# Differential attention and routed experts: the upper half of an fp32 row maximum as its first bf16 part

### Which function is being tuned?

```python
xn = _layernorm(x)                       # x: 4 x 512 x 256, fp32
# attention: 16 heads, two sets of q, k (head size 8), v of head size 16
q1, k1, q2, k2, v = jnp.split(xn @ Wqkv, [C, 2 * C, 3 * C, 4 * C], axis=-1)
A1 = _causal_sdpa(q1, k1, v)             # softmax(q k^T / sqrt(8), causal) v
A2 = _causal_sdpa(q2, k2, v)
diff = A1 - lam * A2
diff = (1.0 - LAMBDA_INIT) * diff / jnp.sqrt(jnp.mean(diff * diff, -1, keepdims=True) + EPS)
attn = diff.reshape(Bx, Tx, Cfull) @ Wproj
# experts: 8, the two best per token, three layers each (gelu, gelu, linear)
gate = jax.nn.softmax(xn @ Wg + bg); topv, topi = jax.lax.top_k(gate, 2)
out = x + attn + sum_over_top2(topv * expert(xn))
```

### What was edited?

The maxima are written into every other row of a wider buffer. The first bf16 part is no longer made by an instruction: it is a strided 16-bit view of the upper half of each fp32 word, which is the maximum cut off, not rounded, to bf16. The second part, the maximum less the first, is written into the upper halves of the words of the row beside it, and the transpose reads both through the same strided view. The cast, its semaphore and VectorE's wait for it are gone.

```diff
-        mx = sb("mx", [P, 2, 2, 2, KB], F32)
-
-        mparts = sb("mparts", [P, 2, 2, 2, 2, KB], BF16)
+        mx = sb("mx", [P, 2, 2, 2, 2 * KB], F32)
+        mparts = mx[:, :, :, :, :].rearrange("p r s q n -> p (r s q n)").bitcast(BF16).rearrange(
+            "p (r s q n w) -> p r s q n w", r=2, s=2, q=2, w=2)[:, :, :, :, :, 1]
...
-                dve.tensor_reduce(mx[:, r % 2, :, c0:c0 + heads, t], src, X, ALU.max
+                top = mx[:, r % 2, :, 0, :].rearrange("p s (c t) -> p s c t", c=2)
+                dve.tensor_reduce(top[:, :, c0:c0 + heads, t], src, X, ALU.max
                                   ).then_inc(s_read, 1)
...
-                m, mp = mx[:, r % 2], mparts[:, r % 2]
+                mp = mparts[:, r % 2]
                 dve.wait_ge(s_read, NG * (4 * i + r + 1) + 2)
-                dve.tensor_copy(mp[:, :, 0], m).then_inc(mx_step, 1)
-                dve.wait_ge(mx_step, 4 * i + r + 1)
-                dve.tensor_tensor(mp[:, :, 1], m, mp[:, :, 0], ALU.subtract).then_inc(mp_ready, 1)
+                dve.tensor_tensor(mp[:, :, 1], mx[:, r % 2, :, 0, :], mp[:, :, 0], ALU.subtract
+                                  ).then_inc(mp_ready, 1)
...
-                pe.transpose(max_out, mparts[:, r % 2].rearrange("p s q c t -> p (s q c t)"), identb[:, :]
+                pe.transpose(max_out, mparts[:, r % 2].rearrange("p s q n -> p (s q n)"), identb[:, :]
                              ).then_inc(max_ps, 1)
```

More of the change, by code:

```diff
@@ L287, in build @@
         s_read = sem("s_read")
-        mx_step = sem("mx_step")
         mp_ready = sem("mp_ready")
```

### What does the profiler show before the change?

One profiled execution on the slowest core, in us unless ns is written; L12 is line 12 of the kernel. 1 busy time (PEld: TensorE's weight loads), 2 busy tenths in 40 slices (PEclk: granted clock), 3 DMA queues, 4 the chain that ended last, 5 costly groups with the idle time before them and its releaser, 6 DMA issues.

```text
span 682.5 us, 17755 instructions
## 1 busy us (share of the span) xinstructions
PE 612.6 (90%) x5570; PEld 435.2 (64%) x5571; DVE 383.5 (56%) x649; ACT 340.8 (50%) x861; POOL 336.8 (49%) x555
## 2 busy tenths in 40 slices
PE   1999569999999999998588999999999999999991
PEld 0455334444444444443278999999999999999980
DVE  4576889999999999997455332222323323222210
ACT  1333248888888888888512333333333333333330
POOL 5234136677667767767733344444344444444321
PEclk9999769999999999999798999999999999999996
DMA  6569723233243333323483121222211211222214
GB/s 196 184 197 305 252 60 95 88 107 109 63 127 80 112 83 112 109 63 104 141 303 100 24 31 31 38 38 31 38 31 31 38 31 31 38 36 33 31 17 138
DMA packets 56699, 62.70 MB, mean 92 GB/s; under 512 B 8251, under 2 KB 48939, under 8 KB 56646
## 3 DMA queue, kind: packets, MB, share of 16 engines
q1 hardware_dynamic: 46838, 51.69, 24.5%
q0 software_dynamic: 8736, 10.43, 9.5%
q10 hardware_dynamic: 1104, 0.32, 0.2%
HBM read 39.84 MB, written 24.33 MB: 94 GB/s over the span
## 4 chain that ended last, share of the span: by engine, by line
PE 65%; DVE 17%; issue 5%; DMA 4%; ACT 3%; SPq 2%; ACTq 1%; DVEq 1%; POOL 1%; POOLq 0%
PE pair L1350 30%; DVE mx L938 11%; PE bank L1373 10%; PE bank L1245 6%; PE bank L1233 4%; PE pair L1182 3%; PE bank L1202 3%; ACT shared L820 2%; PE pair L1329 2%; PE bank L1254 1%; PE pair L1188 1%; DMA wproj_sb<-in_L_attn_Wproj 1%; PE bank L1343 1%; DMA k_stack<-big 1%; DVE mparts L945 1%
## 5 line engine op out<-in xcount | busy, mean ns | idle before, releaser
L820 ACT ACTIVATE shared<-bank 128x512 f32<-128x512 f32 (+2 forms) x384 | 180.6, 522 | 31.9 <-PE bank L1233 28.1
L938 DVE TENSOR_REDUCE mx<-pair 128x4 f32<-128x512 f32 (+2 forms) x192 | 191.9, 1041 | 5.6 <-PE pair L1188 3.3
L868 ACT ACTIVATE d_all<-pair,b12T 128x128 f32<-128x128 f32 x312 | 89.3, 369 | 150.7 <-PE pair L1350 150.7
L1350 PE MATMUL pair<-d_all,x_all 128*128 128x128 f32 x1248 | 145.7, 275 | 0.0
L1350 PEld LDWEIGHTS pair<-d_all,x_all 128*128 128x128 f32 x1248 | 142.4, 192 | 0.3 <-ACT d_all L868 0.2
L1123 DVE COPY d_all<-bank 128x256 f32<-128x256 f32 x39 | 16.6, 425 | 174.3 <-PE bank L1343 174.3
L665 POOL TENSOR_SCALAR_AFFINE_SELECT shared<-shared 128x512 f32<-128x512 f32 x128 | 81.0, 634 | 58.5 <-ACT shared L820 53.6
L1245 PE MATMUL bank<-shared,vbuf 128*32 128x512 f32 (+3 forms) x1024 | 89.9, 445 | 2.2 <-POOL shared L665 0.6
L718 POOL DMA_INDIRECT sums<-d_all,idx x39 | 62.2, 1596 | 46.9 <-ACT d_all L875 28.0
L1373 PE MATMUL bank<-shared,d_all 128*128 x312 | 77.8, 392 | 0.0
L1182 PE MATMUL pair<-big 48*128 48x384 bf16 (+3 forms) x512 | 68.6, 306 | 9.0 <-DVE mx L938 6.3
(11 more groups left out here) (162 smaller groups left out, 653.1 us busy)
## 6 DMA issues: line engine op xcount, KB each, us to landing
big<-in_L_ffn_W SPq DMA_DIRECT2D x20, 512.0 KB, 3.7
big<-q_stack SPq DMA_DIRECT2D x64, 96.0 KB, 2.3
big<-k_stack SPq DMA_DIRECT2D x64, 96.0 KB, 2.4
shared<-in_L_ffn_W SPq DMA_DIRECT2D x8, 512.0 KB, 7.9
q_stack<-big SPq DMA_DIRECT2D x8, 384.0 KB, 3.3
k_stack<-big SPq DMA_DIRECT2D x8, 384.0 KB, 3.3
x_all<-in_L_attn_x SPq DMA_DIRECT2D x4, 512.0 KB, 9.1
q_stack<-big SPq DMA_DIRECT2D x8, 256.0 KB, 3.3
```

Of the source, the lines that this page charges most:

```text
L820: act.activation(pt[kb][:, 2 * h + c0:2 * h + c0 + heads, :], src, ACT.Exp, scale=SCALE).then_inc(exp_done, 1)
L868: ins = act.activation(hT[layer][:, q, c, :], bank[2 * layer + q][:, c * P:(c + 1) * P], ACT.Gelu, bias=b12T[:, bass.ds((layer * NE + e) * ...
L938: dve.tensor_reduce(mx[:, r % 2, :, c0:c0 + heads, t], src, X, ALU.max).then_inc(s_read, 1)
L1350: mm = pe.matmul(o[:, c * P:(c + 1) * P], w[:, k * H + c * P:k * H + (c + 1) * P], rows[:, k, :], start=(k == 0), stop=(k == chunks - 1))
```

### What were the times without the change?

| | |
|---|---|
| median of 3 runs | 683.95 us (683.36 to 685.68) |
| profiled execution: its own time | 684.22 us |
| profiled execution: its span in the trace | 682.5 us |
| busy over the span: TensorE, VectorE, ScalarE, GpSimd | 612.6, 383.5, 340.8, 336.8 us |
| mean granted TensorE clock | 0.967 of full speed |
| VectorE max-reduce (L938), 192 instructions | 191.9 us |
| VectorE cast (L945) and subtraction (L947), 32 each | 14.3 us, 9.3 us |

### Faster or slower?

The edit saved 0.54% of the run time.

The changed kernel takes 680.36 us, median of 11 runs (679.26 to 682.5), against 683.95 us for the kernel before in 11 runs. The ratio is 0.9946, 95% interval 0.9931 to 0.9961: 3.6 us faster, by 2.7 to 4.7 us. 675 us was predicted, with a range of 669 to 680 us.

The account below looks back on a forecast made before the run. VectorE, busy 77.38 of 80 us, was taken to bound the attention units. 28 units x 0.34 us gave 9.5 us (6.2 us at 0.22 us each); 9 us was taken off, for 675 us, between 669 and 680 us.

Parts of the forecast that it names:

- VectorE gets about 0.3 us less to do per unit: Attention units, VectorE's queue: dropping the cast and its gap frees 0.49 us a unit, of which 0.34 us comes back.
- what the subtraction would inherit: Subtraction in the cast's place takes over its wait for GpSimd; where the cast was held, only 0.22 us is saved.
- VectorE sets the pace, so that what leaves its queue shortens every unit: Attention units: VectorE runs back to back, so 0.34 us saved counts in about 28 of 32 units, 9.5 us.
- The way to the other side: Score buffers: TensorE has no real slack, freed VectorE time becomes waiting, about 683 us; chance of within 0.3% was 0.09.

### Why was the prediction wrong?

**VectorE gets about 0.3 us less to do per unit: right.** 0.34 us was forecast: the cast and the gap behind it, 0.49 us, less what the subtraction would inherit, since in the trace before a cast that started beside a 0.73 us instruction of GpSimd took 0.75 us and ended with it. Cast and subtraction took 751 ns together; the subtraction alone now takes 474 ns, held by GpSimd for up to 0.76 us as forecast, and the gap between the two is gone.

**VectorE sets the pace, so that what leaves its queue shortens every unit: this is the step that failed.** The forecast counted the 0.34 us in full in 28 of 32 units, 9.5 us; the steps got shorter by 0.09 us. The pace was read from VectorE being busy for 77.38 of 80 us, and from reduces that waited for TensorE only 0.2 us in 160. Both are true, and they show no slack on the other side: TensorE was level with VectorE at every second turn, the place where a unit's cast and subtraction end and its max-reduces begin. In the kernel before, every second turn had its scores finished 0.04 us before the reduce that reads them started, so the scores set that turn, and no idle time shows because VectorE's parts ended at the same moment. In the other turns VectorE was late by only 0.28 and 0.14 us. Averaged over the four turns that repeat, that is (0.28 + 0.14) / 4 = 0.105 us a step, and 30 steps make 3.2 us, an estimate of the most that dropping the cast could give by this. 3.6 us was measured (2.7 to 4.7), of which the steps show 2.7. A row of the trace before that was not used pointed the same way: TensorE's score matmuls waited for the reduces 3.5 us in the same 160 us, 11 times in 22 units. That is 0.16 us a step and about 5 us over 30 steps, an estimate of what faster reduces could save TensorE; 9 us were forecast.

**The main cause of the measured outcome**: dropping the cast took away most of the 0.1 us per step by which VectorE ran behind TensorE (late by 0.08 us instead of 0.28 in one turn of four, no longer late in another), and the rest of the freed time became waiting for scores (idle time before the reduces from 2.0 to 6.9 us in 160 us). Steps went from 7.490 to 7.399 us, and TensorE's waits for the reduces from 3.5 to 0.6 us. It was shown from two sides. With the subtraction removed too, so that VectorE makes no parts at all, the kernel took 679.46 us and a step 7.391 us: 0.47 us per unit more off VectorE bought 0.008 us. With the cast dropped only in the 16 units where the scores already set the turn, the kernel took 684.0 us, the same as before (ratio 0.9992, 0.9974 to 1.001), a step lost 0.027 us, and TensorE still waited 3.1 us for the reduces.

**The way to the other side was named, and given too little weight.** The prediction said that TensorE, at 76.40 of 80 us, might have no real slack, and priced that at about 683 us. It was so in half of the turns, and in the other half VectorE was behind, so the time came out between the two. By the 3.2 us above, the likeliest case should have lain near 681 us.

**What keeps a step at 7.39 us** once VectorE doesn't is open. With the first scores of a step issued earlier (and the load they need moved forward) the changed kernel took 677.65 us and a step 7.366 us; in about half of the turns the wait moved from the first reduce to the second. TensorE's lines then make most of the chain of waits, with ScalarE's exponentials 6.8%. Dropping the cast was worth 0.10 us a step in that order too. No run gave TensorE less to do, so that it is the limit is argued from these waits and not shown.

### What carries over to other kernels?

An engine that is never idle in a pipelined loop is not by that the only limit: two engines of one loop can be equally long, and then the idle time of each is near zero. Before counting a saving, look up one turn of the loop in the timeline and compare when the waiting instruction started with when the data of the other engine was there. That distance, less the few hundredths of a microsecond that are left when the data decides (0.04 us here), is about what a faster engine can gain in that turn, and it can be averaged over the kinds of turn. The waits of the other engine are worth a look too: here TensorE waited for VectorE only 3.5 us in 160, so a faster VectorE had little to give. Moving work of a loop forward also moves forward the time at which its loads are wanted: here an earlier group of scores cost over 2% until its load was issued earlier too.

### What was not expected of the hardware?

An instruction's record does not say when the next one could have started. On VectorE a reduce started 0.10 us after the start of a 0.18 us subtraction ahead of it, that is before the subtraction's record ended (236.99 and 237.09 us); where it started 0.19 us after (229.26 and 229.45 us), it had in fact waited for scores, and the profile showed no idle time.
